# Full attention's first three units take their upper key halves from float32 copies on the chip

### Which function is being tuned?

```python
x = x + attn_b(layernorm(x))          # relative positions: POS in the kernel
x = x + ffn(layernorm(x))
x = x + L1_attn_a(layernorm(x))       # FULL in the kernel

def L1_attn_a(x, Wq, Wk, Wv, Wo, bo):
    N, S, E = x.shape                 # 1, 512, 128 per core
    left = x[..., :E // 2]
    q = (left @ Wq.T).reshape(N, S, 16, 4)
    k = (left @ Wk.T).reshape(N, S, 16, 4)
    v = (left @ Wv.T).reshape(N, S, 16, 4)
    energy = jnp.einsum('nqhd,nkhd->nqkh', q, k)
    att = jax.nn.softmax(energy / 8 ** 0.5, axis=2)
    out = jnp.einsum('nqkh,nkhd->nqhd', att, v)
    return out.reshape(N, S, E // 2) @ Wo.T + bo
```

### Which lines change?

For units with query tile 0, head group 0 and quarter 0, 1 or 2, the upper key half is made of float32 products over 128 rows: one product per key tile for both heads, of `KW` (K unsplit, all heads' channels in rows 0 to 63; rows 64 to 127 are left over from earlier) with `QZ` (Q unsplit, in which each head's column block is zero outside that head's rows). `KW` and `QW` are written by ScalarE straight from the projections' PSUM banks, ahead of the high pieces; `QZ` is made by two VectorE products with a 0/1 table `headof`, placed after the `bias` of POS's part 1. `QZ` lies in `QP`, `KW` in `QF`, `QW` in the third attention's output tile. The wait for upper keys moves from unit 0 to unit 3. The 40 dummies between the lower halves and unit 0's upper half go. Everything else, the split and the round trip of all of Q and K included, stays.

```diff
--- before.py
+++ after.py
@@ -40,7 +40,7 @@
 
 
 WARM_NORM, WARM_ROOT, WARM_TOTAL, WARM_DOWN = 25, 15, 20, 30
-WARM_AHEAD = (25, 40, 40)
+WARM_AHEAD = {0: 25, 2: 40}
 WARM_GAPS = {"outproj": 7, "turnraw": 8, "ffn_out": 10}
 WARM_INPUT, WARM_LAST = 7, 10
 
@@ -70,7 +70,7 @@
 LOWRANK = 1 + RANK + HID + P
 SECTIONS = (
     ("ident", P), ("wq_a", E), ("wk_a", E), ("wv_a", E), ("bq_a", 1), ("bk_a", 1), ("bv_a", E),
-    ("onehot", IB), ("relwin", RWC), ("relends", 2), ("relpart", 3),
+    ("onehot", IB), ("headof", H), ("relwin", RWC), ("relends", 2), ("relpart", 3),
     ("wq0", E), ("wk0", E), ("wv0", E), ("bq0", 1), ("bk0", 1), ("bv0", E), ("wo0", E), ("bo0", E),
     ("wq1", E), ("wk1", E), ("wv1", 64), ("wo1", E), ("bo1", E),
     ("enc", NA * AH), ("b_enc", 2), ("dec", NA * E), ("b_dec", NA), ("pack", NA * PACK), ("w_base", E), ("iota", NA), ("rank", NA),
@@ -207,6 +207,11 @@
             ("low", "q", a, p), ks[2], qs[2], ("proj_v", a, p), *[e for g in range(2) for what in "kq" for e in places(what, a, p)[g::2]]]
 
 
+def own_far(a, it, hg, q, half):
+
+    return a == FULL and (it, hg, half) == (0, 0, 1) and q < RING
+
+
 def ffn(x, p, made, each):
 
     return ([("turnraw", x, p, made)] + [("hidden", outs, x, p) for outs in sets(FT, each)]
@@ -334,8 +339,6 @@
         order.add("warm", WARM_AHEAD[units[0][0]])
     for k in range(ahead):
         scores(k, 0)
-    if units[0][0] == FULL:
-        order.add("warm", WARM_AHEAD[FULL])
     for k in range(last + 1):
         scored, many = k < len(units), units[0][0] != "a"
         tight = scored and units[k][0] == POS and k >= 2
@@ -451,6 +454,7 @@
 
     mid = [out(POS, "xa", "xb", p) + ffn("xb", p, ("outproj", POS, "xb", p), 1 if p == NP - 1 else 2)
            + norm("xb", p, ("ffn_out", "xb", p)) + [("banks", ODD_BANKS)] * (p == NP - 1) + proj(FULL, p) for p in parts]
+    mid[1][1:1] = [("head_q", FULL, 0, g) for g in range(2)]
     per = len(units_of(POS)) // NT
     copies = [(0, 0, later + [("qh_load", 1)]), (2, 3, [("qh_mask", 1, 0), ("qh_mask", 1, 1), ("prep", 2)])]
     for it in range(2, NT):
@@ -538,12 +542,16 @@
         VO = [sb(f"VO{a}", [P, NT, H, VC]) for a in range(3)]
         QH = sb("QH", [P, 2, H, P])
 
+        QZ = QP[:, :, :].rearrange("p h t -> p (h t)").bitcast(F32).rearrange("p (t h i) -> p t h i", t=2, h=H)
+        KW = QF
+
         picks = QO[:, 0:H // 2, :].rearrange("p h t -> p (h t)").bitcast(F32).rearrange("p (h r) -> p h r", h=H)
         MX = sb("MX", [P, RING, BANK], BF16)
         NM = sb("NM", [P, RING, 4], BF16)
         OS = sb("OS", [P, 2, 2 * P])
         rec = sb("rec", [P, 2, HPG])
         AN = [sb(f"AN{a}", [P, NT, E]) for a in range(3)]
+        QW = AN[WINDOW][:, 0, :]
         ATT = sb("ATT", [E, T])
         arec = sb("arec", [P, NT])
 
@@ -584,6 +592,7 @@
         q_stored, qh_masked = [sem(f"q_stored{p}") for p in range(NP)], sem("qh_masked")
         qh_loaded = [sem(f"qh_loaded{n}") for n in range(2)]
         squared = {by: sem(f"squared_{by}") for by in SQUARED_BY}
+        whole_ready, widened = sem("whole_ready"), sem("widened")
         loss_part, loss_sum, adapter_ready, stored = (sem(n) for n in ("loss_part", "loss_sum", "adapter_ready", "stored"))
 
         def read(e):
@@ -794,6 +803,7 @@
                 pool.memset(ones_f[:, :], 1.0)
                 pool.memset(MID[:, :], 1.0)
                 pool.memset(AN[FULL][:, :, :], 0.0)
+                pool.memset(QW, 0.0)
                 values(2, (FULL, WINDOW))
 
             def values(n, which):
@@ -916,7 +926,12 @@
                 it, hg, q, _ = args
                 nh, ni = shape(a)
                 per_bank = BANK // (nh * ni)
-                if q == 0:
+                far = own_far(a, it, hg, q, half)
+                if far:
+                    pe.wait_ge(widened, ev.last("head_q", a, it, nh * q // 4).args[2] + 1)
+                    if q == 0:
+                        pe.wait_ge(whole_ready, 2)
+                elif q == 0 or half == 1 and own_far(a, it, hg, q - 1, half):
 
                     mine = {part_of(jt) for s, jt in keys(a, it).items() if s // per_bank == half}
                     for what, part in [("k", n) for n in sorted(mine)] + [("q", part_of(it))]:
@@ -936,7 +951,11 @@
                     if a != POS:
 
                         h0 = HPG * hg + nh * q
-                        for h in range(nh):
+                        if far:
+                            ins = pe.matmul(sc[:, s, :, :], KW[:, P * jt:P * jt + P], QZ[:, it, h0:h0 + nh, :],
+                                            start=not begun, stop=False, skip_group_check=True)
+                            begun = True
+                        for h in range(0 if far else nh):
                             ins = pe.matmul(sc[:, s, h, :], at_tile(KO, jt)[:, h0 + h, :], at_tile(QO, it)[:, h0 + h, :],
                                             start=not begun, stop=False, skip_group_check=True)
                             begun = True
@@ -1261,6 +1280,12 @@
                 rows = d_rows(a)
                 b = w(bias, rows) if a != FULL else zero_col[0:rows, :]
                 act.wait_ge(filled, ev.c["filled"])
+                if (high_ is Q3, a, p) == (True, FULL, 0):
+                    act.wait_ge(prep_pool, 2)
+                    act.activation(QW[0:rows, :], M(ev)[0:rows, 0:P], ACT.Copy).then_inc(whole_ready, 1)
+                if (high_ is K3, a, p) == (True, FULL, 1):
+                    act.wait_ge(q_stored[1], 16)
+                    act.activation(KW[0:rows, cols(p)], M(ev)[0:rows, 0:width(p)], ACT.Copy).then_inc(whole_ready, 1)
                 ins = act.activation(high_[0:rows, 0, cols(p)], M(ev)[0:rows, 0:width(p)], ACT.Identity, bias=b)
                 if full is not None:
                     ins = act.activation(full[0:rows, cols(p)], M(ev)[0:rows, 0:width(p)], ACT.Identity, bias=b)
@@ -1485,6 +1510,13 @@
             def proj_k(ev, a, p):
                 rest(ev, Krest, K3, f"bk{a}", a, p)
 
+            def head_q(ev, a, it, g):
+
+                hs = slice(4 * g, 4 * g + 4)
+                dve.wait_ge(whole_ready, 1)
+                dve.tensor_tensor(QZ[:, it, hs, :], QW.unsqueeze(1).broadcast_to([P, 4, P]),
+                                  w("headof")[:, hs].unsqueeze(2).broadcast_to([P, 4, P]), ALU.mult).then_inc(widened, 1)
+
             def mid(ev, what, a, p):
                 rows, all_, rest_ = d_rows(a), *((K3, Krest) if what == "k" else (Q3, Qrest))
                 dve.wait_ge(*read(ev.last(f"proj_{what}", a, p)))
...
@@ -1658,6 +1690,7 @@
     s["keep1"] = np.where(r[:, None] <= r[None, :], 0, NEG).astype(f)
     s["keep0"] = np.where(r[:, None] >= r[None, :], 0, NEG).astype(f)
     s["onehot"] = ((np.arange(IB)[None, :] // TAPS) % STEPS == r[:, None] // 8).astype(f)
+    s["headof"] = (r[:, None] % H == np.arange(H)[None, :]).astype(f)
     s["iota"] = np.broadcast_to(np.arange(NA, dtype=f), (P, NA))
     s["rank"] = NA - s["iota"]
     rep = lambda v: np.broadcast_to(v, (P,) + v.shape[-1:])
```

More of the change, by code:

```diff
@@ L1646, in _ @@
                   colmax, "turn": turn, "norm_a": norm_a, "norm_b": norm_b, "rstd": rstd, "newton": newton, "inverse": inverse, "normalise":
-                  normalise, "proj_q": proj_q, "proj_k": proj_k, "mid": mid, "low": low, "a_v": a_v, "a_out": a_out, "proj_v":
+                  normalise, "proj_q": proj_q, "proj_k": proj_k, "head_q": head_q, "mid": mid, "low": low, "a_v": a_v, "a_out": a_out, "proj_v":
                   proj_v, "renorm": renorm, "bias": bias, "outproj": outproj, "hidden": hidden, "ffn_out": ffn_out, "dec": dec,
```

### Where does the old version spend its time?

The page is one execution under the profiler, slowest core; times in us unless marked ns, Lnnn a source line. Parts: engine busy times, 40 slices in busy tenths (PEclk is TensorE's granted clock), DMA queues, the critical chain, the costliest instruction groups (busy, mean ns, idle before and its releaser), DMA issues.

```text
span 372.9 us, 9768 instructions; the slowest of 8 cores (366.5 to 372.9 us)
## 1 busy us (share of the span) xinstructions
PE 313.9 (84%) x4083; PEld 260.6 (70%) x4083; DVE 230.3 (62%) x622; ACT 156.7 (42%) x356; POOL 39.6 (11%) x62
## 2 busy tenths in 40 slices
PE   8968677999999989878759998897887659997884
PEld 3757567999999878757647676775775637775763
DVE  3575842655554455742558888894568639886555
ACT  6544300433443442453205666565541205544640
POOL 4210004198003000001010000000000110000000
PEclk9999988999999999999978999999998969999999
DMA  6630247440040000012030000000000483000000
GB/s 137 170 141 2 78 114 168 117 111 6 4 114 2 2 2 2 2 30 58 2 84 3 3 2 4 2 2 0 2 3 0 104 170 69 4 2 2 0 2 29
DMA packets 12731, 16.26 MB, mean 44 GB/s; under 512 B 1472, under 2 KB 10560, under 8 KB 12176
## 3 DMA queue, kind: packets, MB, share of 16 engines
q1 hardware_dynamic: 11824, 13.63, 14.8%
q0 software_dynamic: 832, 1.97, 2.5%
q10 hardware_dynamic: 32, 0.04, 0.1%
HBM read 11.24 MB, written 4.39 MB: 42 GB/s over the span
## 4 chain that ended last, share of the span: by engine, by line
PE 62%; DVE 15%; ACT 12%; issue 6%; DMA 3%; SPq 1%; POOL 0%; DVEq 0%; ACTq 0%; POOLq 0%
PE SB L969 10%; PE MB L1082 9%; PE SB L1002 8%; PE SB L940 7%; ACT PT L1206 4%; PE SB L952 4%; DVE MX L1407 3%; PE TB L992 2%; PE TB L853 2%; PE SB L944 2%; ACT sq L1306 2%; PE TB L858 2%; PE SB L866 2%; DVE NM L1415 1%; PE SB L1148 1%
## 5 line engine op out<-in xcount | busy, mean ns | idle before, releaser
L1206 ACT ACTIVATE PT<-SB 128x512 f32<-128x512 f32 x156 | 84.8, 594 | 102.9 <-PE SB L1002 102.8
L1407 DVE TENSOR_REDUCE MX<-SB 128x128 bf16<-128x512 f32 (+3 forms) x122 | 100.1, 825 | 22.0 <-PE SB L940 10.1
L1415 DVE TENSOR_REDUCE NM<-TB 128x2 bf16<-128x256 bf16 (+2 forms) x83 | 38.7, 467 | 35.6 <-PE TB L992 35.1
L1002 PE MATMUL SB<-negident_b,NM 128*128 128x256 bf16 (+1 forms) x372 | 49.7, 261 | 6.4 <-DVE NM L1415 6.3
L969 PE MATMUL SB<-QH,W 128*128 128x128 f32 x320 | 48.4, 288 | 0.0
L940 PE MATMUL SB<-QO,KO 128*128 128x128 bf16 x368 | 35.1, 230 | 14.1 <-DMA QO<-slots_q 6.4
L940 PEld LDWEIGHTS SB<-QO,KO 128*128 128x128 bf16 x368 | 23.1, 101 | 27.1 <-issue 14.2
L969 PEld LDWEIGHTS SB<-QH,W 128*128 128x128 f32 x320 | 41.0, 194 | 0.0
L1002 PEld LDWEIGHTS SB<-negident_b,NM 128*128 128x128 bf16 x372 | 31.3, 99 | 13.3 <-DVE NM L1415 9.3
L1082 PE MATMUL MB<-PT,VO 128*16 128x128 f32 x1088 | 36.5, 274 | 1.8 <-DVE Krest L1479 0.8
L853 PE MATMUL TB<-ident_b 128*128 128x128 bf16 x479 | 32.3, 223 | 1.5 <-ACT rs L1221 1.5
(11 more groups left out here) (226 smaller groups left out, 411.9 us busy)
## 6 DMA issues: line engine op xcount, KB each, us to landing
QH<-q_scratch SPq DMA_DIRECT2D x3, 1024.0 KB, 8.0
W<-packed_dram SPq DMA_DIRECT2D x1, 1874.0 KB, 12.5
W<-packed_dram SPq DMA_DIRECT2D x1, 932.0 KB, 6.9
slots_k<-K SPq DMA_DIRECT2D x4, 192.0 KB, 3.1
slots_q<-Q SPq DMA_DIRECT2D x4, 192.0 KB, 3.2
PT<-packed_dram SPq DMA_DIRECT2D x1, 640.0 KB, 7.7
slots_k<-K SPq DMA_DIRECT2D x4, 128.0 KB, 2.7
slots_q<-Q SPq DMA_DIRECT2D x4, 128.0 KB, 3.6
```

The costliest lines, as they stand in the source:

```text
L1002: ins = pe.matmul(dst, NM[:, r, i:i + 1].broadcast_to([P, P]), negident_b[:, :].unsqueeze(1).broadcast_to([P, reps, P]), start=False, stop ...
L1206: act.activation(probs(a, 2 * it + hg)[:, t, h0:h0 + nh, i0:i0 + ni], slots(a, r)[:, t, :, :], ACT.Exp, scale=8.0 ** -0.5).then_inc(draine ...
L1407: ins = dve.tensor_reduce(dst, src, AX.X, ALU.max)
L1415: dve.tensor_reduce(NM[:, r, 0:q], TB[:, 0:P * q].rearrange("p (q j) -> p q j", q=q), AX.X, ALU.max).then_inc(rowmax_ready, 1)
```

### What were the times without the change?

| what | before |
|---|---|
| time, median of 3 (lowest to highest) | 375.21 us (374.58 to 375.24) |
| the profiled execution: its time, its span | 374.69 us, 372.9 us |
| spans of the 8 cores | 366.5 to 372.9 us |
| mean granted TensorE clock of the cores | 0.961 to 0.972 |
| busy: PE, PEld, DVE, ACT, POOL | 313.9, 260.6, 230.3, 156.7, 39.6 us |
| chain that ended last: PE, DVE, ACT, issue, DMA | 62%, 15%, 12%, 6%, 3% |

### Faster or slower?

New time over old: 0.9892, so faster.

| what | after |
|---|---|
| time, median of 5 (lowest to highest) | 372.37 us (369.97 to 388.96) |
| before, in the same comparison: median of 5 | 375.21 us (374.51 to 376.59) |
| ratio, after to before (95% interval) | 0.9892 (0.9846 to 0.9938) |
| the profiled execution: its time, its span | 372.37 us, 370.5 us |
| spans of the 8 cores | 359.8 to 370.5 us |

The median of 372.37 counts two executions at 387 and 389 us in which two cores of one die ran at a lower clock; the ratio leaves them out, and 0.9892 of 375.21 is 371.2 us. The change gained 4.0 us by the first ratio and 3.7 by the second.

What follows compares the result with a forecast made beforehand. Full attention was taken as one serial stage held up by the upper keys' DRAM round trip. An earlier start gains 3.9 us, less 0.2 (QZ), 0.3 (unit 2) and 0.2 (KO stall): 375.2 - 3.2 = 372.0 us, range 370.6 to 373.7.

Steps and rivals of the forecast that it cites:

- The start of the first unit: Start of full attention: without the DRAM wait the first column maximum comes near 188.1 instead of 192.00, gaining 3.9 us.
- ScalarE's copy into `KW`: On ScalarE ahead of the K rounding: about 0.45 us, sliding VectorE's chain and the DMA chain alike.
- The two VectorE products that make `QZ`: Before full attention: 0.7 us apiece, 1.4 in a gap of 1.17 on the serial path, giving back 0.2 us.
- The float32 product: Upper halves of units 0 to 2 on TensorE: 0.24 us per 256-column product; units 0 and 1 fit before VectorE is free.
- The 0.3 us that the prediction charged: Unit 2's two float32 products, behind the first turn, take about 1.0 instead of 0.55 us at halved clock: 0.3 us lost.
- The clock: TensorE in the first units: halved clock after its idle time, slowing unit 2's float32 products, within the 0.3 us charge.
- two charges that did not show: First units of full attention: 0.3 us for unit 2's float32 products and 0.2 us for unit 3's stall on KO.
- The stall on the upper keys: Unit 3 needs the real KO near 192.0 but could be ready near 191.6: 0.2 us of stall counted.
- The strongest way to the other side: Full attention without dummies: clock stays at 0.50 for many units, some 0.3 us more each; with KO stall, 375.6 us.

Runs made afterwards that it cites:

- second comparison: The changed kernel, unaltered, measured again against the kernel before: median of 7 371.88 us beside 376.00 us, ratio 0.9903 (0.9869 to 0.9937).

### Why was the prediction right in sign and range, and low in size?

The prediction was 372.0 us (370.6 to 373.7) from 375.2, a gain of 3.2. Measured: a median of 372.37, by the ratio 0.9892 a gain of 4.0 us (2.3 to 5.8), and 3.7 in a second comparison. Below, "behind the bias add" counts from the start of VectorE's last bias add of POS, on each core by itself, and the stage runs from there to the end of full attention's last column maximum. A unit is two heads by 128 queries; the upper keys are those of tokens 256 to 511; KO holds the split keys as read back from DRAM, `KW` and `QZ` the unsplit keys and queries that stay on the chip.

**The main cause: the first three units no longer wait for K to travel through DRAM.** Before, TensorE stood idle from 188.6 to 191.6 us and VectorE from 187.7 to 192.0 (4.33 us) until the upper keys had come back, and a serial stage of 62 us began behind that. After, the first column maximum starts 16.4 us behind the bias add on cores at full clock, instead of 20.5 to 21.0. With nothing but that wait put back, the kernel took 376.59 us, 1.0048 of the one before; with nothing but the dummies taken out of the kernel before, it took 375.38 us, ratio 0.9999. So neither the product form nor the removed dummies is the gain.

**The start of the first unit: right on the cores at full clock.** The forecast was a first maximum near 188.1, which is 16.7 us behind the bias add, and 0.2 more for the products that make `QZ`; measured 16.4 on five cores, and 18.2 on the three at half clock, which the forecast did not have. ScalarE's copy into `KW`, which stands ahead of the rounding of K to bf16, was priced as a full 0.45 us of delay for VectorE and for the DMA. It delayed the rounding by 0.27 us (13.72 against 13.45 us behind the bias add), since ScalarE starts the next pass 0.28 us after the first, and VectorE's last copy by 0.19.

**The two VectorE products that make `QZ`: 0.2 forecast, none measured.** Two products of 128x512 took 1.28 us together, and the addition behind them started 1.58 us after the bias add, exactly as before (172.94 - 171.36 and 173.45 - 171.87).

**The float32 product: mis-sized by two.** The prediction divided a row of six instructions by six and called it 0.24 us a product. Each float32 product is two instructions in the records: a unit's two products are four instructions, a row of 1.08 us at full clock, against 0.40 for a row of four bf16 products. At full clock hardly anything of it showed: unit 0's were done at 181.0, before VectorE was free at 181.5, and unit 1's, which were to fit there too, waited for VectorE's value copy and ran while VectorE worked on unit 0. At half clock the eight instructions of two units took 3.73 us and VectorE waited 1.53. The 0.3 us that the prediction charged was for unit 2's products, and these cost nothing on either kind of core: the subtraction of unit 0's maximum, which stands behind them on TensorE, started 0.06 us after its input was ready. In the Trainium skill, "FP8 and Floating Point Precision", section "TensorE Precision Notes", true FP32 is 4 passes through the array. By that rule, and with bf16's 0.055 us from one product's start to the next for 128 columns in the trace, an estimate for 256 columns is 4 x 0.11 = 0.44 us; the trace agrees, with float32 instructions starting 0.21 to 0.27 us apart, 0.43 to 0.49 us a product.

**The clock: the step that failed.** The prediction took over the half-clock stretch of the kernel before for every core and charged 0.3 us to it, without giving anything back. Before, all eight cores were at 0.50 for 3.4 to 6.8 us over the first units. After, five of eight had no such stretch; their first eight units took 0.8 us less in the mean (14.04 us from the first maximum to unit 8's, against 14.6 to 15.2), which with 4.3 for the start makes their 5.15 us. No run separates the clock from the rest of this 0.8. Three of eight fell earlier, during the last projections and ahead of the float32 products. Their start gained 2.55 us and their stage 3.0. The mean of the eight is 4.3. On the five cores the forecast of 3.2 lacks 0.6 at the start, 0.3 and 0.2 for two charges that did not show, and the 0.8. On the three cores two misses cancel: the start came 1.2 us later than forecast, and the rest went 0.9 better. That the single number 3.2 lies close to their 3.0 is luck.

**The stall on the upper keys: 0.2 forecast, none in this trace, but no margin.** The charge was for unit 3, the first that needs the upper keys from DRAM. All cores took its upper half straight behind the lower one. In a variant with 13 more dummies ahead of the projections three of eight cores waited there and had it 3.8 to 4.2 us after the copy was issued, where the others had it after 2.6 at most. Before, the products ran 2.26 us after the issue (189.32 to 191.58). In the Trainium skill, "DMA: Bandwidth & Descriptors", section "🔬 Anatomy of one DMA — SWDGE (gpsimd) path", the cost of one copy that GpSimd issues is fitted as about 2.0 us plus bytes over 436 GB/s. For the copy of 96 KB that GpSimd issues here that is an estimate of 2.2 us; it landed 2.6 to 2.9 us after its issue on the eight cores of the kernel before, and after 3.8 to 4.2 on the three late ones, and the measurement decides.

**The strongest way to the other side did not happen.** It was that without the dummies the clock would fall earlier and stay low, and that with the stall on KO this would eat the gain. It fell earlier on three cores, for 6.8 us, which is no longer than before. With the dummies put back it also fell on three of eight, for 3.4 us, the dummies took 3.74 us there, and the stage was longer on both kinds of core: 79.4 against 77.7 us and 81.0 against 79.9.

**How much of the wait must be covered.** With only unit 0 freed, the first maximum was as early as 16.4 us, unit 1 waited (4.45 us of idle TensorE), and the time was 375.26 us, ratio 1.0026. With three units freed the wait was covered; two were not tried. That the variant with one unit had a stage about 1 us shorter and a time not shorter at all is not explained.

What sets which core's clock halves stays open. Two cores of one run had the same 15.3 us of work (TensorE busy 11.93 and 11.94 us) and went different ways; fillers in two gaps were followed by no early half-clock stretch on eight cores of one trace, against four of eight unchanged, and the time was the same (371.76 and 371.88 us).

### What carries over to other kernels?

Where a stage starts with data that go out to memory and back only to change their layout, the first few units can be fed by a slower product on data that is already on the chip; enough units have to be fed to cover the whole trip, as unit 0 alone gained nothing here and three gained 3.7 to 4.0 us. Dummies meant to keep the clock up are free while they stand in a wait, and become serial work once the wait is gone (1.7 us here). Price a product from the number of instructions that it makes, and look at all cores of a trace before a clock dip is put into a sum as a constant.

### What was not expected of the hardware?

- The same program on eight cores took the same stretch in kinds that go with the granted clock: 77.69 to 77.71 us on five cores at full clock and 79.86 to 79.90 on three that were at 0.50 for 6.8 us. In a repeat it was 77.7 on four, 78.5 to 78.6 on three that were at 0.50 for 3.4 us, and 80.1 on one with 6.8.
- An idle time put down to "issue" (2.97 us before) was a wait for a copy: the same wait, moved to another product, is put down to the copy into KO (4.91 us).
- One copy of 96 KB served its first user 2.2 to 2.5 us after its issue on the eight cores of the kernel before, and 3.8 to 4.2 us after it on three cores of the variant with fillers.
